# Queries and keys stored once and repeated on read-back, and a rearranged opening, in a two-layer attention and experts kernel

**Trace summary.** The page is one execution under the profiler, slowest core; times in us unless marked ns, Lnnn a source line. Parts: engine busy times, 40 slices in busy tenths (PEclk is TensorE's granted clock), DMA queues, the critical chain, the costliest instruction groups (busy, mean ns, idle before and its releaser), DMA issues.

```text
span 995.3 us, 21770 instructions
## 1 busy us (share of the span) xinstructions
PE 713.3 (72%) x8338; PEld 514.4 (52%) x8338; DVE 594.3 (60%) x1467; ACT 359.6 (36%) x596; POOL 321.9 (32%) x322
## 2 busy tenths in 40 slices
PE   2457547528765677777976767787589999999960
PEld 1235335416642345554654545565358888887640
DVE  3269989807682578887878798889512222221432
ACT  2357426405533043343342424232324333343320
POOL 5233558833154231301010105775000000003775
PEclk8568869959975587777788878788789999999995
DMA  7849927557316631707151416331116666661222
GB/s 194 177 104 211 215 62 172 135 119 170 87 49 128 149 82 33 183 18 176 23 110 36 96 22 133 87 85 45 55 37 192 192 185 191 188 198 54 85 74 72
DMA packets 102781, 114.98 MB, mean 116 GB/s; under 512 B 11998, under 2 KB 89292, under 8 KB 99532
## 3 DMA queue, kind: packets, MB, share of 16 engines
q1 hardware_dynamic: 95276, 97.05, 40.7%
q0 software_dynamic: 7424, 16.79, 5.9%
HBM read 72.47 MB, written 46.18 MB: 119 GB/s over the span
## 4 chain that ended last, share of the span: by engine, by line
PE 28%; DVE 27%; POOL 14%; issue 10%; DMA 10%; ACT 5%; SPq 5%; DVEq 0%; POOLq 0%; ACTq 0%
DVE wide_all L953 6%; POOL tables L628 6%; DMA tables<-in_L_ffn_w 5%; PE psS L1535 4%; PE psN L1964 4%; POOL x_slots L524 4%; DVE wide_all L686 3%; DVE granules L961 3%; PE psS L1769 3%; PE psN L1570 2%; ACT XN L1238 2%; PE psS L1775 2%; DMA qs<-mT 2%; PE psA L1487 2%; SPq L402 1%
## 5 line engine op out<-in xcount | busy, mean ns | idle before, releaser
L1394 ACT ACTIVATE wide_all<-wide_all 128x1024 f32<-128x1024 f32 x80 | 84.5, 1057 | 203.9 <-DVE wide_all L953 192.5
L1535 PE MATMUL psS<-qs,ks 48*64 48x256 bf16 (+7 forms) x2048 | 118.7, 259 | 38.4 <-DVE wide_all L953 28.2
L686 DVE SCALAR_TENSOR_TENSOR wide_all<-wide_all,cap 128x1024 f32<-128x1024 f32 x80 | 110.0, 1391 | 57.9 <-ACT wide_all L1283 57.6
L1535 PEld LDWEIGHTS psS<-qs,ks 48*64 48x64 bf16 (+1 forms) x2048 | 95.6, 120 | 82.7 <-DVE wide_all L953 35.6
L628 POOL DMA_INDIRECT tables<-y_slots,slots_at x64 | 61.4, 959 | 236.4 <-DMA y_slots<-tables 217.2
L961 DVE TENSOR_REDUCE granules<-psS 128x8 f32<-128x512 f32 x160 | 105.9, 685 | 24.5 <-PE psS L1775 23.2
L1570 PE MATMUL psN<-wide_all,vals 128*32 128x192 f32 (+3 forms) x2048 | 106.4, 345 | 13.9 <-DVE wide_all L686 10.4
L1769 PE MATMUL psS<-ks,qs 48*64 48x128 bf16 (+3 forms) x1024 | 74.9, 265 | 48.7 <-DVE granules L961 43.0
L1283 ACT ACTIVATE wide_all<-psS 128x1024 f32<-128x1024 f32 x80 | 80.9, 1022 | 59.8 <-PE psS L1535 58.6
L953 DVE TENSOR_TENSOR wide_all<-psS,tables 128x512 f32<-128x512 f32 (+2 forms) x192 | 86.3, 505 | 26.3 <-PE psS L1535 26.2
L1457 ACT ACTIVATE wide_all<-psS,tables 128x256 f32<-128x256 f32 x160 | 62.8, 474 | 107.0 <-PE psS L1954 54.1
(11 more groups left out here) (239 smaller groups left out, 1072.7 us busy)
## 6 DMA issues: line engine op xcount, KB each, us to landing
tables<-in_L_ffn_w SPq DMA_DIRECT2D x80, 256.0 KB, 2.9
qs<-scr_q SPq DMA_DIRECT2D x32, 384.0 KB, 6.2
ks<-scr_k SPq DMA_DIRECT2D x32, 384.0 KB, 9.5
scr_q<-q_parts SPq DMA_DIRECT2D x32, 192.0 KB
scr_k<-k_parts SPq DMA_DIRECT2D x32, 192.0 KB
tables<-x_slots SPq DMA_DIRECT2D x40, 128.0 KB, 2.2
y_slots<-tables SPq DMA_DIRECT2D x40, 128.0 KB, 2.9
scr_q<-q_parts SPq DMA_DIRECT2D x32, 128.0 KB
```

Of the source, the lines that this page charges most:

```text
L686: dve.scalar_tensor_tensor(out=to, in0=to, scalar=CLIP_LO, in1=top, op0=ALU.max, op1=ALU.min).then_inc(clipped, 1)
L1394: act.activation(probs[i], probs[i], ACT.Exp).then_inc(exp_done, 1)
L1535: last = pe.matmul(ps[r:r + BLK, w, at:at + width], kb[r:r + rows, p, t0 + BLK * b:t0 + BLK * (b + 1)], qb[r:r + rows, p, t0 + BLK * b:t0 ...
```

**Old kernel.**

| | before |
|---|---|
| time, median of 3 | 996.37 us (993.46 to 998.17) |
| profiled execution | 997.4 us, span 995.3 us |
| PE (TensorE matmul) | 713.3 us busy, 72% |
| DVE (VectorE) | 594.3 us, 60% |
| ACT (ScalarE) | 359.6 us, 36% |
| POOL (GpSimd) | 321.9 us, 32% |
| DMA | 114.98 MB, mean 116 GB/s |

**Computes.**

```python
xn = _layernorm(x)
x = x + attn0(xn, Wqkv, Wout) + ffn0(xn, wg, W, b)     # causal, clipped scores; 8 experts, one per token
xn = _layernorm(x)
x = x + attn1(xn, ...) + ffn1(xn, ...)                 # offset attention with a gate; 2 of 8 experts and a shared one

# attention of layer 0
q, k, v = (xn @ Wqkv.T split in heads)
scores = clip(q @ k.T * SCALE, -10, 10) + causal_mask
out = (softmax(scores) @ v) @ Wout.T
```

**Modification.**

- `spread` stores each piece once: 6 stores of 128 KB a step in place of 12 (64, 128 or 192 KB, 1.5 MB in all). The order is hi of q and k, then mid and lo of q, then mid and lo of k. `load` reads the 48 rows of each half in three parts with a repeated source where a piece stands in several places: 12 reads a step in place of 4, with the same bytes.
- X comes in four transfers: two of one step, one of two steps, and the last four steps behind the first read-back.
- GpSimd fills `ks` and half of `vals` before the pieces of step 0, the rest after the power of the second and third step.
- The statistics' buffers hold all 32 tiles; the power and what VectorE does around it run in groups: step 0, step 1, steps 2 and 3, steps 4 to 7.
- The weights of later stages are turned before the second projection, and the turns and normalisations of steps 2 to 7 move.

The diff, cut to its core:

```diff
-PLACES = {"q": ((0, 3, 1), (4, 2, 1), (3, 1, 1)), "k": ((1, 3, 2), (2, 2, 2), (0, 1, 1))}
+KEPT = {"q": (0, 2, 1), "k": (1, 2, 0)}
+RUNS = {"q": ((0, 0, 1, 3), (3, 1, 2, 1), (5, 2, 1, 1)), "k": ((0, 0, 1, 1), (1, 1, 2, 2), (5, 1, 1, 1))}
 HROWS = 48
...
 FIRST_EXPERTS = NS - 3
+GROUPS = (range(0, 1), range(1, 2), range(2, 4), range(4, NS))
 AT_ONCE = 4
...
-    scr_q = nc.dram_tensor("scr_q", (2, P, PAIRS * SC), BF16, kind="Internal").ap()
-    scr_k = nc.dram_tensor("scr_k", (2, P, PAIRS * SC), BF16, kind="Internal").ap()
+    scr_q = nc.dram_tensor("scr_q", (2, 2, 3, DK, PAIRS * SC), BF16, kind="Internal").ap()
+    scr_k = nc.dram_tensor("scr_k", (2, 2, 3, DK, PAIRS * SC), BF16, kind="Internal").ap()
     scr_line = nc.dram_tensor("scr_line", (2, H, LINE), F32, kind="Internal").ap()
...
+        def group_of(step):
+            if step >= NS:
+                return len(GROUPS) + step - NS
+            return [step in group for group in GROUPS].index(True)
+        def group_tiles(step):
+            steps_of = range(step - NS, step - NS + 1) if step >= NS else GROUPS[group_of(step)]
+            return slice(steps_of[0] * ST, (steps_of[-1] + 1) * ST)
...
             sp.dma_start(wv0[:, P:P + E], wg0).then_inc(w_in, 16)
-            sp.dma_start(X[:, ST:2 * ST, :], x_tiles[:, ST:2 * ST, :]).then_inc(x_rest, 16)
-            sp.dma_start(X[:, 2 * ST:NT, :], x_tiles[:, 2 * ST:NT, :]).then_inc(x_last, 16)
+            sp.dma_start(X[:, ST:2 * ST, :], x_tiles[:, ST:2 * ST, :]).then_inc(x_second, 16)
+            sp.dma_start(X[:, 2 * ST:4 * ST, :], x_tiles[:, 2 * ST:4 * ST, :]).then_inc(x_rest, 16)
             layer = [0]
...
-                for w, scr, n in (("q", scr_q, 0), ("k", scr_k, 1)):
-                    for i, (done, count) in enumerate(((hi_done, 2 * step + n + 1), (mid_done, 2 * step + n + 1), (lo_done, 2 * step + n + 1))):
-                        sp.wait_ge(done, count)
-                        first, copies, stride = PLACES[w][i]
-                        for h2 in range(2):
-                            sp.dma_start(bass.AP(tensor=scr.tensor,
-                                                 offset=scr.offset + (P * (step % 2) + BLK * h2 + DK * first) * PAIRS * SC,
-                                                 ap=[[SC, BLK], [DK * stride * PAIRS * SC, copies], [1, SC]]),
-                                         bass.AP(tensor=parts[w][:].tensor,
-                                                 offset=parts[w][BLK * h2:BLK * (h2 + 1), i, :].offset,
-                                                 ap=[[3 * SC, BLK], [0, copies], [1, SC]])).then_inc(scratch_in, 16)
-                sp.wait_ge(scratch_in, 192 * (step + 1))
+                for n, i in ((0, 0), (1, 0), (0, 1), (0, 2), (1, 1), (1, 2)):
+                    w, scr, done = "qk"[n], (scr_q, scr_k)[n], (hi_done, mid_done, lo_done)[i]
+                    sp.wait_ge(done, 2 * step + n + 1)
+                    sp.dma_start(scr[step % 2, :, KEPT[w][i]].rearrange("h d (a t) -> h (d a) t", a=PAIRS),
+                                 parts[w][:, i, :]).then_inc(scratch_in, 16)
+                sp.wait_ge(scratch_in, 96 * (step + 1))
...
                     sp.wait_ge(consts, 5)
-                for scr, to in ((scr_q, qs), (scr_k, ks)):
+                for w, scr, to in (("q", scr_q, qs), ("k", scr_k, ks)):
                     for h2 in range(2):
-                        rows = slice(BLK * h2, BLK * h2 + HROWS)
-                        sp.dma_start(to[step % 2][rows].rearrange("r a t -> r (a t)"), scr[step % 2, rows, :]).then_inc(qk_in[step % 2], 16)
+                        for place, part, length, copies in RUNS[w]:
+                            at, rows = BLK * h2 + DK * place, DK * length * copies
+                            from_ = scr[step % 2, h2, part]
+                            sp.dma_start(to[step % 2][at:at + rows].rearrange("r a t -> r (a t)"),
+                                         bass.AP(tensor=from_.tensor, offset=from_.offset,
+                                                 ap=[[0, copies], [PAIRS * SC, DK * length], [1, PAIRS * SC]])).then_inc(qk_in[step % 2], 16)
...
             load(0)
+            sp.dma_start(X[:, 4 * ST:NT, :], x_tiles[:, 4 * ST:NT, :]).then_inc(x_last, 16)
             spread(1)
...
             def power(step):
-                pool.wait_ge(var_done, step + 1)
-                pool.tensor_tensor(rstd0[:], var_eps[:], minus_half[:], ALU.pow).then_inc(pow_done, 1)
+                tiles = group_tiles(step)
+                pool.wait_ge(var_done, group_of(step) + 1)
+                pool.tensor_tensor(rstd0[:, tiles], var_eps[:, tiles], minus_half[:, tiles], ALU.pow).then_inc(pow_done, 1)
...
+            def constant_rows(u):
+                return pool.memset(ks[u][:].rearrange("p a t -> p (a t)").bitcast(F32), TWO_ONES)
+            def clear_values(u):
+                pool.memset(vals[u][:, :, :, 0:2 * DK], 0.0)
+                return pool.memset(vals[u][:, :, :, 2 * DK + 2:VW], 0.0)
...
             power(0)
+            constant_rows(0)
             power(1)
+            constant_rows(1).then_inc(consts, 1)
+            clear_values(0)
+            clear_values(1).then_inc(consts, 1)
             low(0)
-            for u in range(2):
-                last = pool.memset(ks[u][:].rearrange("p a t -> p (a t)").bitcast(F32), TWO_ONES)
-            last.then_inc(consts, 1)
-            for u in range(VB):
-                pool.memset(vals[u][:, :, :, 0:2 * DK], 0.0)
-                last = pool.memset(vals[u][:, :, :, 2 * DK + 2:VW], 0.0)
-            last.then_inc(consts, 1)
+            power(2)
+            clear_values(2)
+            clear_values(3).then_inc(consts, 1)
             low(1)
-            power(2)
...
                 if s == 0:
-                    for step in range(3, 6):
-                        power(step)
                     low(2)
-                    power(6)
-                    power(7)
+                    power(4)
                 elif s + 2 < NS and s not in (3, 4):
...
                 for t in range(ST):
-                    dve.bn_stats(stats[:, t, :], tokens(step, t)).then_inc(stat_done, 1)
+                    dve.bn_stats(stats[:, step % NS * ST + t, :], tokens(step, t)).then_inc(stat_done, 1)
                 dve.wait_ge(stat_done, (step + 1) * ST)
...
                 for t in range(ST):
-                    dve.bn_aggr(moments[:, t, :], stats[:, t, :]).then_inc(mom_done, 1)
-                dve.wait_ge(mom_done, (step + 1) * ST)
-                dve.tensor_scalar(var_eps[:], moments[:, :, 1], EPS, None, ALU.add).then_inc(var_done, 1)
+                    at = step % NS * ST + t
+                    dve.bn_aggr(moments[:, at, :], stats[:, at, :]).then_inc(mom_done, 1)
+                tiles = group_tiles(step)
+                if tiles.stop == (step % NS + 1) * ST:
+                    dve.wait_ge(mom_done, (step + 1) * ST)
+                    dve.tensor_scalar(var_eps[:, tiles], moments[:, tiles, 1], EPS, None, ALU.add).then_inc(var_done, 1)
...
-                dve.wait_ge(pow_done, step + 1)
-                dve.tensor_tensor(newton[:], rstd0[:], rstd0[:], ALU.mult).then_inc(newt, 1)
-                dve.wait_ge(newt, 4 * step + 1)
-                dve.tensor_tensor(newton[:], newton[:], var_eps[:], ALU.mult).then_inc(newt, 1)
-                dve.wait_ge(newt, 4 * step + 2)
-                dve.tensor_scalar(newton[:], newton[:], -0.5, 1.5, ALU.mult, ALU.add).then_inc(newt, 1)
-                dve.wait_ge(newt, 4 * step + 3)
-                if step >= 2:
-                    dve.wait_ge(xn_done, step - 1)
-                dve.tensor_tensor(rstd[:, step % 2], rstd0[:], newton[:], ALU.mult).then_inc(newt, 1)
-                dve.wait_ge(newt, 4 * step + 4)
-                dve.scalar_tensor_tensor(out=shift[:, step % 2], in0=moments[:, :, 0], scalar=-1.0, in1=rstd[:, step % 2],
+                tiles, group = group_tiles(step), group_of(step)
+                dve.wait_ge(pow_done, group + 1)
+                dve.tensor_tensor(newton[:, tiles], rstd0[:, tiles], rstd0[:, tiles], ALU.mult).then_inc(newt, 1)
+                dve.wait_ge(newt, 4 * group + 1)
+                dve.tensor_tensor(newton[:, tiles], newton[:, tiles], var_eps[:, tiles], ALU.mult).then_inc(newt, 1)
+                dve.wait_ge(newt, 4 * group + 2)
+                dve.tensor_scalar(newton[:, tiles], newton[:, tiles], -0.5, 1.5, ALU.mult, ALU.add).then_inc(newt, 1)
+                dve.wait_ge(newt, 4 * group + 3)
+                if step >= NS:
+                    dve.wait_ge(xn_done, NS)
+                dve.tensor_tensor(rstd[:, tiles], rstd0[:, tiles], newton[:, tiles], ALU.mult).then_inc(newt, 1)
+                dve.wait_ge(newt, 4 * group + 4)
+                dve.scalar_tensor_tensor(out=shift[:, tiles], in0=moments[:, tiles, 0], scalar=-1.0, in1=rstd[:, tiles],
                                          op0=ALU.mult, op1=ALU.mult).then_inc(normal_at, 1)
...
```

(102 more changed lines are left out.)

**Effect.** Change in run time: +24.8%.

The changed kernel takes 1242.85 us (median of 4 runs, 1239.67 to 1246.55) against 996.01 us (median of 4) before: a ratio of 1.2481, with a 95% interval of 1.2432 to 1.253. It is 247 us slower, and far outside the predicted range.

The account below looks back on a forecast made before the run. The prediction took the opening as one chain of waits, with no engine full where the change acts. 12 us for the first score plus 3 minus 2 gave 13 us saved: 983 us, range 974 to 993.

Parts of the forecast that it names:

- the landing of the stores: Step 0: six stores follow the last piece at 19.96 us, land near 22.5 us; reads had begun at 24.87 us.
- the time to landing: Step 0 read-back: twelve reads issue for 5 us, 7.9 to 9.5 us to landing, buffers full near 32 us.
- the first score: End of the opening: first score matmul moves from 43.98 to about 32 us, 12 us, all on the path.
- The risk that the prediction named: All sixteen steps: reads of 8 to 32 rows land later, 2 us each, kernel 1015 us; chance of slower 0.05.
- The opening: Before the first score: one chain of waits; earlier fills and read-back gain 12 us, with 3 minus 2 more, 13 us.
- the statistics' saved trips to GpSimd: Step 0: loses trips to GpSimd for the power, perhaps 3 us back.
- less 2: Late last megabyte of X, queued behind the reads, and turns moved into step 1: about 2 us taken back.

**Why the prediction was wrong.**

- **The main cause: the stores ran on 2 of the 16 DMA engines.** The change writes each piece once, as one transfer of 128 rows which in DRAM are two halves of 64 rows with a gap. While the last stores of step 0 landed, 13.1% of the 16 engines' time was busy, 2.1 engines, and the read-back could begin only 10.54 us after the last issue. In two kernels with the same six stores and the same order, and reads of 8 rows without repeats in both, the time was 1178.98 us with the gap and 1020.96 us with the 128 rows equally spaced in DRAM: 158 us from that layout. In the changed kernel itself, cutting each store into its two halves of 64 rows, at the same addresses, took the time from 1242.85 to 1058.74 us: 184 of the 247 us lost. The Trainium skill, "DMA: Bandwidth & Descriptors" (section "Why a DMA increments its semaphore by 16 and not by 1"), gives the rule that the slowest dimension of both sides sets the number of engines, each of which ends its share with a write of its own. The trace agrees: two packets under 512 B for each of these stores, and 1,345 fewer over the kernel with the gap than without it, where 16 steps of 6 stores on 2 engines in place of 16 make 1,344.
- **The step that failed: the landing of the stores.** The prediction let the six stores land 2.5 us after the last piece (19.96 us, so 22.5 us), by the time at which the reads of the kernel before had begun, as if half the bytes could not take longer. They landed at 34.12 us. It looked at bytes and at the number of issues, and not at how a transfer of the new shape is spread over the engines. That term returns in all 16 steps: the waits behind the last store are 10.5 to 13.2 us each and 178 us of the chain. The issues of the stores became long too and hold another 24% of the chain (a median of 2.6 us for a store of keys, 0.34 us where the rows are equally spaced). Since the reads and SyncE's later work stand behind both, score matmuls idled 98.2 us for the keys and another 90.6 us for the maxima (`qs<-mT`, 5.0 us before) that the same queue brings. These figures cannot be added up; what the stores' shape costs is the 158 to 184 us above. A small part of the 34.12 us has another reason: the last piece itself came at 23.10 us. With equally spaced rows the reads of step 0 began 1.7 us after the last issue, within the 2.5 us forecast.
- **The second miss: the repeated reads.** The prediction let the unchanged 1.5 MB set the time to landing, so that the buffers would be full 9.5 us after the stores had landed. From the first read to the first score it took 25.6 us in the changed kernel, and 25.5 us with the stores alone cut into halves; with one read for each copy in place of the repeats 20.5 us, and with the four reads of the kernel before 11.9 us. In the last 7.6 us of it 12.5% of the 16 engines' time was busy: a read whose first dimension is 2 or 3 copies was spread over few engines too. Over the whole kernel, one read for each copy took the time from 1058.74 to 1016.45 us with the stores in halves, 42 us; with the stores left as they were, cutting the reads down to single pieces of 8 rows took it from 1242.85 to 1178.98 us, 64 us. Reading the same rows more than once is not the reason, since those kernels read them just as often.
- **The risk that the prediction named** was small reads that land later, 2 us in each of 16 steps and 1015 us in the end. The direction was right, the transfer was the wrong one: the stores cost between 2.5 and over 4 times as much as the repeats. With neither repeats nor narrow stores the kernel stayed at 1016.45 us, close to that figure and 32 us above the one with the old stores and reads (984.11 us), but it was not shown to be for that reason. Its reads are of 8 and 16 rows, 18 a step in place of 4, and its first score waited 13.04 us for keys; which of these makes the 32 us was not taken apart.
- **The opening: the sum right by luck, its terms not.** With the rearranged opening and the old transfers the kernel took 984.11 us, 12.5 us less than before (ratio 0.99, 0.9866 to 0.9935), where the prediction had 13. But the first score came at 39.74 us, 4.2 us earlier than the 43.98 us of before, where 12 us were forecast. The reads began 5.4 us later than forecast (27.86 us), of which some 3 us are the last piece: moving GpSimd's fills ahead of the pieces put them beside VectorE's work, whose small `newton` operation took 2.2 us in place of 0.17 (that the fills slow it was not tested by itself). The rest is the twelve old stores, behind whose last piece the reads began 4.9 us later, as before. And the reads needed 11.9 us instead of 9.5, with all 16 engines busy (100.0%), partly with the rest of X, which the change puts right behind them. The other 8 us were gained behind the first score, where the prediction had put 1 us (3 for the statistics' saved trips to GpSimd, less 2). Whether the saved trips were worth more than that, or the rest of the new order did it, no run takes apart.

**What to carry to other kernels.**

A transfer with half the bytes can take five times as long to land (10.54 us behind the last store here, 2.05 us with the old stores in the same opening): look at the first dimension of its address pattern on both sides. Leading dimensions of 2 (halves with a gap) and of 2 or 3 (copies) were slow here, one unbroken group of 48, 64 or 128 rows was not. If a buffer in DRAM is yours to lay out, order its dimensions so that one store's rows follow each other at one distance; here that reordering alone was worth 158 us. The profile shows the fault at a glance: a low, even share of the DMA engines during a wait for one transfer (13.1% here), and, in a window with few transfers, two packets under 512 B for each of them where a fast store had 16.

**What the runs showed of the hardware that was not expected.**

Issues to the queue became long as well: a store of keys was issued in a median of 2.6 us in the changed kernel (0.61 us before) and in 18.5 us at most, and 24% of its chain is SyncE at the line of the stores. The tile `scr_k` of the kernel after and of the kernel before (min/median/max in ns):

```profile
L315 SPq DMA_DIRECT2D scr_k<-k_parts x48: 513/2632/18470, 17.3 to 848.1; - x48
```

```profile
L304 SPq DMA_DIRECT2D scr_k<-k_parts x96: 597/612/1969, 19.5 to 613.0; - x96
```

In the two kernels that differ only in the gap between the halves of a store, the median is 2.6 us with the gap and 0.34 us without it, so the long median belongs to the gap. Single long issues need no gap: the first store issued behind the reads of step 0 and the last transfer of X took 17.66 us in the changed kernel, 17.47 us with the stores in halves, and still 9.48 us with equally spaced rows and reads without repeats. Why an issue is held so long was not tested.

Two groups of 32 rows that touch in DRAM, written as two dimensions, ran as one of 64: 14,062 small packets (under 512 B) either way. Only groups with a gap between them stayed two.
